# An expert layer whose outputs are added to sums in DRAM by accumulating scatters, with the copy to out issued at the last used tile

## The chip, the cores and the metric

The kernel runs on one core of a Trainium2 chip. The metric is the time of one execution on the device, in microseconds (us). A core has five engines with a queue each: TensorE (PE, matmuls), VectorE (DVE), ScalarE (ACT), GpSimd (POOL) and SyncE (SP, which here only issues DMAs), and 16 DMA engines that all of them share. Engines meet through semaphores: each waits in its own queue's order.

## What is computed

A block of a transformer on x of 4 x 1024 rows of 256: cross attention on a layer norm of x, then a mixture of experts on a layer norm of the result. Cut to what matters here:

```python
x = x + tanh(g_xattn) * cross_attention(layernorm(x), ctx)
h = layernorm(x)
shared = (silu(h @ sw1) * (h @ sw2)) @ sw3                 # 1024 hidden columns
scores = sigmoid(h @ router_w)                             # 16 experts
_, top_idx = top_k(scores + expert_bias, 2)                # 2 experts for each row
gates = scores at top_idx, else 0
routed = sum over e of (silu(h @ w1[e]) * (h @ w2[e])) @ w3[e] * gates[:, e]
x = x + tanh(g_ffn) * (shared + routed)
```

## The kernel before

Two blocks, each with a program for every engine. The first does the attention, the second norm and the router, chunk after chunk (8 chunks of 512 rows, CH, of 4 tiles of 128 rows). It leaves x in SBUF (x_sb), the normed rows in DRAM in two arrangements (xn2_rows, xn2T_cols) and, in SBUF, gate, the product of each row's two scores with tanh(g_ffn).

The second block, which the change is about, has three stages.

Stage one is the shared expert. For each chunk TensorE multiplies xT (a chunk of xn2T_cols) by the weights in three passes of high and low parts, 8 blocks of hidden columns (HT), each counted by h_done; add_outputs on VectorE adds the result to x_sb and counts y_added. In chunk 0 VectorE also ranks the rows of each expert (slots_ready) and finds each tile's expert, tile_e (tiles_ready). Meanwhile GpSimd scatters every row twice into slots_x, a DRAM array of 80 tiles of 128 slots in which each expert has whole tiles, and beside it each slot's home into slot_home: where the tile's output row goes in y_rows, a DRAM array of 2 x 4096 rows and one spare row for each slot. SP's queue carries all loads in a hand-written order: weights w12 of experts 2 to 15, w3 of experts 0 to 7, xT and rows for the chunks, then w12 of experts 0 and 1 (load_w12(slice(0, EARLY)), whose place in SBUF the rows had), the first two tiles xs, and after the last h_done w3 of the rest and homes.

Stage two splits the weights w12 into w12_hi (ScalarE, from the last h_done on, once all of w12 is loaded) and w12_lo (VectorE 11 experts, GpSimd 5).

Stage three runs all 80 tiles in a software pipeline, used or not. In step t TensorE turns xs of tile t+3, multiplies tile t+2 by w12 (up), turns hidden of t+1 and multiplies t by w3 (down); ScalarE casts xsT_hi and computes silu, VectorE makes xsT_lo, hid, hidT and ys, the tile's output. There are two buffers of each. SP loads xs of tile t+2 when tile t has been turned. GpSimd (store_tile) scatters ys to y_rows, for tile t once t-2 has landed (ys_stored). When all tiles have landed, SP loads y_rows back, 512 KB for each chunk and each k of the two, VectorE adds it times gate to x_sb (L1594), and SP stores out.

## Time and profile before

| | us |
|---|---|
| Time, median of 3 runs | 946.49 (940.38 to 947.17) |
| The profiled execution's own time | 946.92 |
| Its span, first to last instruction | 945.1 |
| TensorE busy | 806.5 (85%) |
| VectorE busy | 509.2 (54%) |
| ScalarE busy | 351.6 (37%) |
| GpSimd busy | 304.1 (32%) |

The durations below come from the one profiled execution, whose time is 1.8 us longer than its span. The page has each engine's busy time; what it does not tell is in which stage an engine is the one that the others wait for. For this one goes to the table by stretches of time, to the chain of waits, and to the timelines where one stage hands over to the next.

### The profile page before, as it was taken

Reading aid. Unit: us, or ns where it says so; the run is one execution under the profiler, and the core shown is the slowest. Engines: PE = TensorE matmul, PEld = TensorE weight load, DVE = VectorE, ACT = ScalarE, POOL = GpSimd, SP = SyncE. Lnnn points to the kernel's source line nnn. Section 1 sums busy time; section 2 is a strip of 40 time slices with the busy share of each in tenths; the row PEclk is TensorE's granted clock in tenths of the full one; section 3 lists DMA queues with packets and bytes.
Section 4 is the critical chain, followed back from the end, with each engine's and each line's share of the span. In section 5 each row is a group of like instructions: output and inputs, shape, how many; then the busy total and the mean of one; then the engine's idle time right before and its main releaser. Section 6 shows DMA issues by size and latency. Waiting matters only on the chain.

```text
span 945.1 us, 14571 instructions
## 1 busy us (share of the span) xinstructions
PE 806.5 (85%) x4180; PEld 618.9 (65%) x4181; DVE 509.2 (54%) x1265; ACT 351.6 (37%) x676; POOL 304.1 (32%) x413
## 2 busy tenths in 40 slices
PE   4785999999998873998999999999199999999910
PEld 2453666666665442787888888888088888888800
DVE  1563776776775331563434433434855555555547
ACT  2223667566665632322233323324422222222200
POOL 3001012112201101057572570652524444444410
PEclk9886999999999965899999999999599999999965
DMA  8963557566374202955430230214423232323269
GB/s 140 247 181 111 169 145 205 165 181 198 120 227 150 89 23 72 357 107 99 102 73 17 101 71 30 87 33 139 30 78 99 95 99 95 100 94 100 85 219 336
DMA packets 113525, 119.81 MB, mean 127 GB/s; under 512 B 35293, under 2 KB 91853, under 8 KB 113485
## 3 DMA queue, kind: packets, MB, share of 16 engines
q1 hardware_dynamic: 99192, 99.49, 37.8%
q0 software_dynamic: 8960, 18.92, 6.0%
q10 hardware_dynamic: 5333, 0.90, 0.6%
q8 instruction: 21, 0.34, 0.2%
q14 instruction: 19, 0.16, 0.1%
HBM read 65.82 MB, written 53.14 MB: 126 GB/s over the span
## 4 chain that ended last, share of the span: by engine, by line
PE 43%; DVE 7%; DMA 5%; ACT 2%; issue 2%; SPq 1%; DVEq 1%; POOL 0%; POOLq 0%; ACTq 0%
PE bank L1611 11%; PE bank L1612 11%; PE bank L1613 11%; PE bank L1684 7%; DMA xT<-xn2T_cols 3%; DVE w_lo L1530 2%; PE bank L1661 2%; PE bank L1677 2%; DMA w<-y_rows 1%; DVE x_sb L1519 1%; DVE act_s L1492 1%; DMA y_rows<-ys,tile_home 1%; DVE x_sb L1594 1%; ACT act_hi L1381 1%; DVE act_lo L1495 0%
## 5 line engine op out<-in xcount | busy, mean ns | idle before, releaser
L855 DVE TENSOR_REDUCE mx<-S 128x2 f32<-128x308 f32 x256 | 107.4, 470 | 45.1 <-PE S L1030 43.8
L1340 POOL DMA_INDIRECT y_rows<-ys,tile_home x80 | 78.7, 984 | 134.9 <-DMA y_rows<-ys,tile_home 98.7
L1611 PE MATMUL bank<-xT_hi,s_hi 128*128 128x512 f32 x256 | 102.1, 399 | 4.1 <-DVE act_s L1492 3.1
L1612 PE MATMUL bank<-xT_lo,s_hi 128*128 128x512 f32 x256 | 101.7, 397 | 0.0
L1613 PE MATMUL bank<-xT_hi,s_lo 128*128 128x512 f32 x256 | 100.6, 393 | 0.0
L1492 DVE TENSOR_TENSOR act_s<-act_s,bank 128x512 f32<-128x512 f32 x64 | 44.0, 687 | 103.2 <-ACT act_s L1379 103.1
L687 ACT ACTIVATE probs<-S 128x512 f32<-128x512 f32 x160 | 89.8, 600 | 15.2 <-PE S L1042 7.8
L1320 POOL DMA_INDIRECT slots_x<-w,idx x64 | 66.2, 1034 | 73.7 <-DMA w<-xn_rows 52.3
L1611 PE MATMUL bank<-w_hi,xsT_hi 128*128 x160 | 70.9, 443 | 20.5 <-DVE xsT_lo L1537 20.5
L1379 ACT ACTIVATE act_s<-bank 128x512 f32<-128x512 f32 x64 | 38.3, 598 | 121.8 <-PE bank L1613 121.8
L1684 PE MATMUL bank<-w,hidT 128*128 x320 | 82.5, 380 | 0.4 <-DVE ys L1556 0.4
L1030 PE MATMUL S<-k_st,q_st 96*128 96x308 f32 x256 | 74.3, 374 | 6.4 <-DMA q_st<-query_rows 6.0
L1542 DVE TENSOR_TENSOR hid<-hid,bank 128x256 f32<-128x256 f32 x80 | 33.7, 421 | 82.6 <-ACT hid L1404 82.6
L1611 PE MATMUL bank<-s_hi,act_hi 128*128 128x256 f32 x256 | 72.7, 284 | 2.4 <-DVE x_sb L1519 2.4
L1322 POOL DMA_INDIRECT slot_home<-home_now,idx x64 | 66.1, 1032 | 25.6 <-issue 25.3
L1612 PE MATMUL bank<-s_lo,act_hi 128*128 128x256 f32 x256 | 72.4, 283 | 0.0
L1613 PE MATMUL bank<-s_hi,act_lo 128*128 128x256 f32 x256 | 72.4, 283 | 0.0
L1495 DVE TENSOR_TENSOR act_lo<-act_s,act_hi 128x512 fp32r<-128x512 f32 x64 | 44.4, 693 | 44.0 <-ACT act_hi L1381 44.0
L1404 ACT ACTIVATE hid<-bank 128x256 f32<-128x256 f32 x80 | 30.7, 384 | 95.6 <-PE bank L1613 95.6
L1042 PE MATMUL S<-q_st,k_st 98*128 98x512 f32 x128 | 58.2, 510 | 9.3 <-DVE mx L855 9.3
L1613 PE MATMUL bank<-w_hi,xsT_lo 128*128 x160 | 63.9, 400 | 0.0
L1612 PE MATMUL bank<-w_lo,xsT_hi 128*128 x160 | 63.8, 399 | 0.0
(169 smaller groups left out, 1619.9 us busy)
## 6 DMA issues: line engine op xcount, KB each, us to landing
q_st<-query_rows SPq DMA_DIRECT2D x48, 256.0 KB, 4.5
slots_x<-zeros SPq DMA_DIRECT2D x40, 256.0 KB, 4.4
xs<-slots_x SPq DMA_DIRECT2D x80, 128.0 KB, 2.0
w<-y_rows SPq DMA_DIRECT2D x16, 512.0 KB, 8.2
w<-in_L_ffn_routed_w_dram SPq DMA_DIRECT2D x4, 1792.0 KB, 17.5
x_sb<-in_x_dram SPq DMA_DIRECT2D x8, 512.0 KB, 5.5
query_rows<-qh SPq DMA_DIRECT2D x16, 256.0 KB, 2.0
query_rows<-ql SPq DMA_DIRECT2D x16, 256.0 KB, 2.0
```

The costliest lines, as they stand in the source:

```text
L687: s.activation(probs[:, g % 2, i, :], bank(q, "ST", u)[:], ACT.Exp, scale=SCALE).then_inc(probs_ready, 1)
L855: v.reduce_max(mx[:, t, :, p], bank(q, kind, u)[:, 0:2 * SK].rearrange("p (k i) -> p i k", i=2), AX).then_inc(sa_read, 1)
L1030: mm(bank(q, kind, u)[:, 0:2 * SK], q_st[chunk % 3][0:ROWS, p, t * P:(t + 1) * P], k_st[chunk // 2 % 2][0:ROWS, keys_of(p)[2]], start=True ...
L1042: last = mm(into, keys[:, first:first + 2 * P - 1:2], q_st[q % 3][:, p, :], start=True, stop=True)
L1320: pool.indirect_dma_start(out=x_rows, out_offset=at_slot, in_=rows[i][:, t, :], in_offset=None).then_inc(rows_placed[i], 16)
L1322: pool.indirect_dma_start(out=slot_home, out_offset=at_slot, in_=home_now[i][:, t, k:k + 1], in_offset=None).then_inc(rows_placed[i], 16)
L1340: pool.indirect_dma_start(out=y_rows, out_offset=bass.IndirectOffsetOnAxis(ap=tile_home[i][:], axis=0), in_=ys[i][:], in_offset=None).then ...
L1492: v.tensor_tensor(act_s[m % 4][:], act_s[m % 4][:], bank[2 + m % 2][:], ALU.mult).then_inc(prod_ready, 1)
L1611: mm(out_, lhs_hi, rhs_hi, start=start, stop=False)
L1612: mm(out_, lhs_hi, rhs_lo, start=False, stop=False)
L1613: return mm(out_, lhs_lo, rhs_hi, start=False, stop=stop)
L1684: last = mm(bank[6 + i][:, 0:D], hidT[i][:, r, :], w3[:, bass.ds(e, 1), r, :].rearrange("p o n -> p (o n)"), start=r == 0, stop=r == NR - 1)
```

## The change

y_rows and its reload go. A DRAM array sums takes their place: SP stores each chunk of x_sb, with the shared expert's part added, into it (the base, store_base), and the scatters of the tiles add to it (compute_op=ALU.add) what is now ys times gate. So slot_home holds two words for a slot, home and gate; a slot without a row has a spare row of sums and gate 0. homes lies where x_sb was, and is loaded when all bases have landed; VectorE copies tile_home and multiplies ys by the gate. There are four ys buffers and ys_stored semaphores (YS).

Two tiles of one expert never add to the same row, but tiles of different experts may. So tile t waits for t-2 always, and for t-1 only if its expert is another one: VectorE works out tile_wait, a count for each tile, of which GpSimd loads one into a register for each store. For tiles 1 to 5 the wait for t-1 is fixed. VectorE also counts how often each of the four semaphores rises by used tiles (all_landed). SP waits for these counts and copies sums to out, eight DMAs from DRAM to DRAM, while the unused tiles are still computed. The loads of xs for tile 2 and on are issued by ScalarE in turn_in.

Besides, the rows of a chunk are dealt to partitions in another order (four neighbouring rows in one partition), so that x, the bases and out move in larger pieces, and SP's loop over the chunks is written out.

```diff
+    x_t = x.rearrange("b (c p t) d -> p (b c) t d", p=P, t=CHUNK_TILES)
...
+    slot_home = nc.dram_tensor("slot_home", [TILES * P, 2], I32, kind="Internal").ap()
+    sums = nc.dram_tensor("sums", [T + TILES * P, D], F32, kind="Internal").ap()
...
# SP
-                sp.wait_ge(tiles_ready, 1)
+                sp.wait_ge(tiles_ready, 2)
                 load_w3(slice(0, LATE))
-                with sp.Fori(1, NCH // 2) as j:
+                def store_base(c):
+                    sp.wait_ge(y_added, c + 1)
+                    sp.dma_start(sums_t[:, c], x_chunks[:, c]).then_inc(base_stored, 16)
+
+                for j in range(1, NCH // 2):
                     for i in range(2):
...
+                        if c >= 3:
+                            store_base(c - 3)
...
+                for c in range(NCH - 3, NCH - 1):
+                    sp.wait_ge(h_done, HT * (c + 2))
+                    store_base(c)
                 for i in range(2):
                     sp.wait_ge(rows_placed[i], NCH // 2 * N_SCATTER)
                 load_w12(slice(0, EARLY))
...
                 load_w3(slice(LATE, E))
+                store_base(NCH - 1)
+                sp.wait_ge(base_stored, 16 * NCH)
+                sp.dma_start(homes[:], slot_home.rearrange("(t p) o -> p t o", p=P), allow_slow_non_contiguous=True
                              ).then_inc(homes_loaded, 16)
-                run_tiles(sp, 2, TILES, load_tile)
...
+                counts = [sp.value_load(all_landed[0:1, i:i + 1], min_val=16 * (TOPK * T // P // YS),
+                                        max_val=16 * (TILES // YS)) for i in range(YS)]
+                for i in range(YS):
+                    sp.wait_ge(ys_stored[i], counts[i])
+                    sp.sem_inc(sp_holds, 1)
+                for c in range(NCH):
+                    rows_ = slice(c * CH, (c + 1) * CH)
+                    sp.dma_start(out_rows[rows_, :].rearrange("(p t) d -> p t d", p=P),
+                                 sums[rows_, :].rearrange("(p t) d -> p t d", p=P)).then_inc(out_stored, 16)
# GpSimd
                 def store_tile(t, i):
...
+                    first = isinstance(t, int) and t < YS + 2
+                    if not first:
+                        prior = pool.value_load(tile_wait[0:1, bass.ds(t, 1)], min_val=16, max_val=16 * (TILES // YS))
                     pool.wait_ge(home_ready, t + 1)
                     pool.wait_ge(ys_ready, t + 1)
+                    if first and t >= 1:
+                        pool.wait_ge(ys_stored[(t - 1) % YS], 16 * ((t - 1) // YS + 1))
+                    if not first:
+                        pool.wait_ge(ys_stored[(i - 2) % YS], (t - 2 - (i - 2) % YS) * (16 // YS) + 16)
+                        pool.sem_inc(pool_holds, 1)
+                        pool.wait_ge(ys_stored[(i - 1) % YS], prior)
                     pool.sem_inc(pool_holds, 1)
                     pool.indirect_dma_start(
-                        out=y_rows, out_offset=bass.IndirectOffsetOnAxis(ap=tile_home[i][:], axis=0),
-                        in_=ys[i][:], in_offset=None).then_inc(ys_stored[i], 16)
+                        out=sums, out_offset=bass.IndirectOffsetOnAxis(ap=tile_home[i][:], axis=0),
+                        in_=ys[i][:], in_offset=None, compute_op=ALU.add).then_inc(ys_stored[i], 16)
# ScalarE, turn_in
                     act.wait_ge(xs_turned, t + 1)
+                    if not isinstance(t, int) or t + 2 < TILES:
+                        load_tile(t + 2, i)
                     after(act, up_done, t - 1)
# VectorE, tiles_experts and outputs
-                    v.tensor_scalar(tile_e[:], tile_f[:], float(E - 1), None, ALU.min).then_inc(tiles_ready, 1)
+                    then(v.tensor_scalar(tile_e[:], tile_f[:], float(E - 1), None, ALU.min))
+
+                    then(v.tensor_tensor(same[:, 1:TILES], tile_f[:, 1:TILES], tile_f[:, 0:TILES - 1], ALU.is_equal))
+                    v.scalar_tensor_tensor(tile_wait[:, 1:TILES], same[:, 1:TILES], -16.0, landed[:, YS:YS + TILES - 1],
+                                           ALU.mult, ALU.add).then_inc(tiles_ready, 1)
+                    dve.wait_ge(tiles_ready, 1)
+                    then(v.tensor_scalar(same[:], iota_t[:], end_e[0:1, E - 1:E], None, ALU.is_lt))
+                    then(v.reduce_sum(tile_f[:, 0:YS], same[:].rearrange("p (n i) -> p i n", i=YS), AX))
+                    v.tensor_scalar(all_landed[:], tile_f[:, 0:YS], 16.0, None, ALU.mult).then_inc(tiles_ready, 1)
...
-                    v.tensor_copy(ys[i][:], bank[6 + i][:, 0:D]).then_inc(ys_ready, 1)
+                    v.tensor_copy(tile_home[i][:], homes[:, bass.ds(t, 1), 0]).then_inc(home_ready, 1)
+                    v.tensor_scalar(ys[i][:], bank[6 + i % 2][:, 0:D], gates_in[:, bass.ds(t, 1), 1], None, ALU.mult
+                                    ).then_inc(ys_ready, 1)
```

SP's queue between the shared expert and the tiles, before: the loads of w12 for the first two experts (two issues for w1 and two for w2), which wait for the last scatters (rows_placed), xs for the first two tiles, then w3, which waits for the last h_done, and homes.

```order
L1218 DMA w12<-in_L0_ffn_routed_w1_dram 128x2x256 [waits rows_placed1,rows_placed0]
L1218 DMA w12<-in_L0_ffn_routed_w2_dram 128x2x256
L1218 DMA w12<-in_L0_ffn_routed_w1_dram 128x2x256
L1218 DMA w12<-in_L0_ffn_routed_w2_dram 128x2x256
L1250 DMA xs0<-slots_x 128x256
L1250 DMA xs1<-slots_x 128x256
L1224 DMA w3<-in_L0_ffn_routed_w3_dram 128x8x256 [waits h_done]
L1224 DMA w3<-in_L0_ffn_routed_w3_dram 128x8x256
L1257 DMA homes<-slot_home 128x80x1
```

The same place of the changed kernel:

```order
L1242 DMA sums<-x_sb 128x1024 [waits y_added,h_done] x2
L1225 DMA w12<-in_L0_ffn_routed_w1_dram 128x2x256 [waits rows_placed1,rows_placed0]
L1225 DMA w12<-in_L0_ffn_routed_w2_dram 128x2x256
L1225 DMA w12<-in_L0_ffn_routed_w1_dram 128x2x256
L1225 DMA w12<-in_L0_ffn_routed_w2_dram 128x2x256
L1263 DMA xs0<-slots_x 128x256
L1263 DMA xs1<-slots_x 128x256
L1231 DMA w3<-in_L0_ffn_routed_w3_dram 128x8x256 [waits h_done]
L1231 DMA w3<-in_L0_ffn_routed_w3_dram 128x8x256
L1242 DMA sums<-x_sb 128x1024 [waits y_added]
L1272 DMA homes_4729<-slot_home 128x80x2 [waits base_stored]
```

Two stores of bases, chunks 5 and 6, have come ahead of w12; the second waits for the count of h_done that w3 waits for. The third store and its landing have come ahead of homes.

GpSimd's queue in the loop over the tiles, two stores of it, before (ISA and REGISTER_ALU are waits with a computed count and register arithmetic):

```order
L1336 ISA [waits ys_stored0]
L1336 COPY tile_home0<-homes 128x1
L1337 REGISTER_ALU
L1340 DMA y_rows<-ys0_4706,tile_home0 18432x256 [waits home_ready,ys_ready]
L1336 ISA [waits ys_stored1]
L1336 COPY tile_home1<-homes 128x1
L1337 REGISTER_ALU
L1340 DMA y_rows<-ys1,tile_home1 18432x256 [waits home_ready,ys_ready]
```

And two stores of the changed kernel:

```order
L1344 TENSOR_LOAD tile_wait
L1344 ISA x2
L1345 REGISTER_ALU
L1350 ISA [waits ys_ready,home_ready]
L1354 DMA sums<-ys2_4719,tile_home2 14336x256 [waits ys_stored0,ys_stored1]
L1344 ISA
L1344 TENSOR_LOAD tile_wait
L1344 ISA x2
L1345 REGISTER_ALU
L1354 DMA sums<-ys3_4720,tile_home3 14336x256 [waits ys_stored1,home_ready,ys_ready,ys_stored2]
```

The copy of tile_home has left the queue, and a load of a register from tile_wait has come in; the waits for stores now stand right before the scatter.

ScalarE's queue in the same loop, before:

```order
L188 REGISTER_ALU [waits xs_turned]
L1399 CAST xsT_hi0_4707<-bank0 128x256 [waits up_done]
L1402 REGISTER_ALU
L188 REGISTER_ALU [waits up_done]
L1404 ACTIVATE hid1<-bank3 128x256 [waits hid_turned]
```

And in the changed kernel:

```order
L1411 ISA [waits xs_turned]
L1411 DMA xs0<-slots_x 128x256
L189 REGISTER_ALU
L1419 CAST xsT_hi0_4721<-bank0 128x256 [waits up_done]
L1422 REGISTER_ALU
L189 REGISTER_ALU [waits up_done]
L1424 ACTIVATE hid1<-bank3 128x256 [waits hid_turned]
```

The load of xs stands between the wait for the turned tile and the cast of it.

## Rows read from the trace of the kernel before

**Rows 1.** Windows: stage; busy us (x instructions) of each engine; granted clock, DMA share, GB/s.
```profile
374.00:655.00 281.00, 272.30 (x1505) 235.01 (x1506) 119.22 (x183) 86.43 (x138) 137.06 (x150) 0.98 0.37 99
655.00:690.00 35.00, 12.75 (x65) 10.56 (x64) 27.03 (x24) 18.42 (x24) 16.36 (x6) 0.66 0.48 73
690.00:904.00 214.00, 211.27 (x1093) 174.52 (x1091) 121.73 (x313) 58.35 (x154) 92.90 (x158) 1.00 0.30 95
904.00:945.10 41.10, 0.00 (x0) 0.00 (x0) 26.39 (x64) 0.00 (x0) 0.98 (x1) 0.53 0.94 309
```

**Rows 2.** The chain of waits at the end: start us, us, what.
```profile
904.02 2.45 DMA y_rows<-ys,tile_home
...
929.61 8.40 DMA w<-y_rows
```

**Rows 3.** Windows again: one stretch of the last stage.
```profile
930.00:935.00 5.00, 0.00 (x0) 0.00 (x0) 4.09 (x11) 0.00 (x0) 0.00 (x0) 0.50 1.09 373
```

**Rows 4.** Timeline, the scatters' issues on GpSimd: start, us, [idle before].
```profile
881.48 0.98 POOL L1340 DMA_INDIRECT y_rows<-ys,tile_home  x1 [1.60 <-DMA y_rows<-ys,tile_home]
...
892.16 0.98 POOL L1340 DMA_INDIRECT y_rows<-ys,tile_home  x1 [1.51 <-DMA y_rows<-ys,tile_home]
...
902.02 0.98 POOL L1340 DMA_INDIRECT y_rows<-ys,tile_home  x1 [0.82 <-POOL tile_home L1336]
...
904.02 0.98 POOL L1340 DMA_INDIRECT y_rows<-ys,tile_home  x1 [0.82 <-POOL tile_home L1336]
```

**Rows 5.** Timeline of SP's queue between the stages.
```profile
647.12 1.93 SPq L1218 DMA_DIRECT2D w<-in_L_ffn_routed_w_dram  x4
...
655.15 1.00 SPq L1224 DMA_DIRECT2D w<-in_L_ffn_routed_w_dram  x2
```

**Rows 6.** DMA issues: count, KB each, median us to landing.
```profile
xs<-slots_x SPq DMA_DIRECT2D x80, 128.0 KB, 2.0
...
y_rows<-ys,tile_home POOLq DMA_INDIRECT x80, 2.4
slots_x<-w,idx POOLq DMA_INDIRECT x64, 6.4
...
w<-in_L_ffn_routed_w_dram SPq DMA_DIRECT2D x4, 256.0 KB, 4.0
...
homes<-slot_home SPq DMA_DIRECT2D x1, 40.0 KB, 13.3
```

**Rows 7.** Timeline of the split: ScalarE's casts, TensorE's first matmul.
```profile
657.03 15.24 ACT L1393 CAST w_hi<-w 128x1024 fp32r<-128x1024 f32 x16
...
682.49 0.79 PE L1611 MATMUL bank<-w_hi,xsT_hi 128*128 x1 [20.45 <-DVE xsT_lo L1537]
```

**Rows 8.** The chain of waits, chunk 0 to 2 of the shared expert.
```profile
412.35 0.20 DVE tile_e L1475
...
413.99 25.28 DMA xT<-xn2T_cols
...
442.93 0.43 PE bank L1612
...
446.16 0.23 PE bank L1611
```

**Rows 9.** SP's line 1250, issues: ns min/median/max, first and last start.
```profile
L1250 SPq DMA_DIRECT2D xs<-slots_x x80: 332/333/5136, 649.1 to 888.6; - x80
```

**Rows 10.** Timeline of one step in the tiles.
```profile
705.73 0.42 DVE L1537 TENSOR_TENSOR xsT_lo<-bank,xsT_hi 128x256 fp32r<-128x256 f32 x1 [0.20 <-ACT xsT_hi L1399]
...
706.72 0.38 ACT L1404 ACTIVATE hid<-bank 128x256 f32<-128x256 f32 x1 [1.02 <-PE bank L1613]
...
707.74 0.48 PE L1611 MATMUL bank<-w_hi,xsT_hi 128*128 x1
```

**Rows 11.** TensorE's line 1655, the register load of a tile's expert.
```profile
L1655 PEldq TENSOR_LOAD <-tile_e x112: 296/302/495, 681.5 to 899.7; - x112
```

**Rows 12.** The page's line on DMA packets.
```profile
DMA packets 113525, 119.81 MB, mean 127 GB/s; under 512 B 35293, under 2 KB 91853, under 8 KB 113485
```

## What was predicted before the changed kernel ran

> **What bounds the kernel now.** I read the table by stage first [rows 1]. From 374 to 655 us (shared expert) and from 690 to 904 us (80 tiles of the routed experts) TensorE is busy 97 and 99% of the time; between them lie 35 us in which VectorE splits the weights, and after 904 us lie 41 us without one matmul. The chain of waits [rows 2] says what these are: the last scatter into y_rows takes 2.45 us from 904.02 us, then the reloads of y_rows (8.40 us for the last on the chain), the additions and the stores of out follow to 945.1 us. The DMA engines are full there, 1.09 of their time at 373 GB/s [rows 3]. In the tiles a step takes (892.16 - 881.48) / 4 = 2.67 us [rows 4], set by TensorE. So a gain can come from the last 41 us, and a loss from whatever makes a tile, or the stage between, longer.
>
> **What goes at the end.** Evaluating the reference's router on its own inputs gives 3220, 330, 3432, 29, 163, 298, 452 and 268 rows for the experts that get any, so 26+3+27+1+2+3+4+3 = 69 used tiles; tiles 69 to 79 hold nothing, but are computed. Before, nothing of the output moves until tile 79 has landed, at 904.02 + 2.45 = 906.5 us. Now the sums are complete when tile 68 has landed. Tile 68's scatter stands two steps before the row at 881.48 us (tile 70, counted back from 79), so at about 876.1 us. Behind it eight DRAM to DRAM copies of 512 KB move 4.19 MB, against 12.6 MB (8.4 read from y_rows, 4.2 stored) before. No row shows a copy from DRAM to DRAM. At the rate of rows 3 it takes 4.19 / 0.373 = 11.2 us; if each byte read and written shares that rate, 22.5 us. I take 15, nearer the first, because it is the engines that rows 3 show full. The time from tile 68's issue to the loop's old end is 906.5 - 876.1 = 30.4 us, so the copies lie beside the unused tiles at either price, and what ends last is the tile loop: 945.1 - 906.5 = **38.6 us removed**. (The Trainium skill, "DMA: Bandwidth & Descriptors", section "Latency and other measured facts", has 207 GB/s for a copy between HBM tensors; by that figure I would estimate 20 us, still inside the 30.4. No row here shows such a copy.)
>
> **Between the stages: +4.7 us.** SP runs in order. Before, it loads the weights of experts 0 and 1 (four issues, 1.93 us) at 647.12 us, 8 us before the shared expert's last h_done, which its load at 655.15 us waits for [rows 5]. Now the store of chunk 6's base, with its wait for that same h_done, stands ahead of them. So: 655.2 + 0.4 for the store's issue + 1.9 for the four + 4.0 to land [rows 6] = 661.5 us, and somewhat later with 0.5 MB of base ahead in the queue; say 662. ScalarE's first w_hi waits for all of w12; it began at 657.03 us [rows 7], so it comes 5.0 us later. VectorE's addition of chunk 7 no longer waits 0.3 us after its first piece, which gives 0.3 back. The rest, w_lo until the matmul at 682.49, follows in one piece. Bounds: 4.2 us (no queueing) and 7.0 us (the base at half the rate of rows 3, 2.8 us, wholly ahead). TensorE already falls to its lower clock in this stage, a mean of 0.66 in rows 1, and idles 20.45 us before the matmul of rows 7; idling longer costs nothing more.
> The homes' load (13.3 us before [rows 6]) now waits for the last base: y_added at about 666, landed by 672, homes by 685. VectorE needs them at its first output, 691.3 + 5 us. Covered by 11 us; if it were not, each us late is one us of PE.
>
> **In chunk 0 of the shared expert: +1.1 us.** Five more small VectorE steps stand between tile_e and tiles_ready, 0.20 us each [rows 8], and SP's load of xT for chunk 2 waits for that. This load is on the chain: 25.28 us, behind which TensorE restarts, at 442.93 us still with 0.43 us between matmuls and at 446.16 us with 0.23. I pass the delay on whole; bounds 0 (the queue is full anyway) and 1.5. GpSimd's third copy of 0.2 us in each chunk and the bases ahead of the rows in SP's queue push the last scatter from 647 to about 650 us, still before 655: nothing. The x loads in pieces of 4 KB, and the 8 byte homes in as many pieces as the 4 byte ones, I cost at nothing; the first could give 0.5 us.
>
> **The steady tile step: 0.** (a) ScalarE issues the load of xs, 0.33 us on SP [rows 9], call it 0.45 with register work, ahead of the cast to xsT_hi. VectorE's xsT_lo, which waits for that cast, runs from 705.73 to 706.15, and TensorE takes the pair in its next up, at 707.74 [rows 10]: 1.6 us of slack, and silu comes at 706.72, after the delayed cast has ended. (b) VectorE's four operations take 1.7 of 2.67 us; copying tile_home adds 0.2. (c) GpSimd at its fastest issues every 904.02 - 902.02 = 2.00 us [rows 4]. It loses the 0.19 copy and gains a register load, 0.30 us on TensorE's sequencer [rows 11], some register work and one wait more: I estimate 2.4 us, under 2.67. (d) An accumulating scatter: a plain one lands in 2.4 us; adding must also read the rows, and the nearest read is xs, 2.0 us [rows 6]. So 2.4 to 4.4, and I take 3.4; no row shows one. Store t waits for store t-2: 3.4 + 0.8 (the idle before the last issue, rows 4) = 4.2 us of 5.34. It holds up to 4.5 us.
>
> **Where a store waits for the one before:** tiles 1 to 5, and the eight changes (tiles 26, 29, 56, 57, 59, 62, 66, and 69 as first unused). There the issues stand 4.2 us apart instead of 2.67: 1.5 us of lag each, of which 0.3 us per other tile is made good. The four buffers let VectorE run until the lag is about 10.7 - 0.8 - 3.4 = 6.5 us. Tiles 1 to 5 build at most 7.5, long gone by tile 26; the six changes from 56 to 69 leave about 5 at tile 68 and some 3 at the last. TensorE feels none of it, but the end does: **+2.9 us** (0 to 6), and **+1.0 us** (0 to 2) as the last landing is longer.
>
> **The copies against the small transfers: +2 us.** They start at 876.1 + 5.8 + 5 + 3.4 = 890.3 us and fill the engines until 905 while xs and the scatters go on. Under load a scatter took 6.4 us in the median instead of 2.4 [rows 6]. An xs load has about 3 us in reserve, the stores have their buffers. I take 2, bounds 0 and 14 (second rival).
>
> **Sum.** 946.9 (the profiled execution, with a span of 945.1; the median of the runs is 946.5, 0.4 under) - 38.6 + 4.7 + 1.1 + 2.9 + 1.0 + 2.0 = **920.0 us**.
>
> **Rivals.**
> *The small costs vanish (15%).* If adding lands like a plain store and the copies disturb nothing, the last three terms are 0: 914 us. For it: the engines are busy only 0.30 of the time in the tiles [rows 1].
> *The copies starve the tiles (22%).* Each copy is 16 pieces of 32 KB, where all but 40 of the 113525 packets now are under 8 KB [rows 12]. If a small transfer must let one such piece pass for each of its own eight rows per engine, an xs load issued early in the copies lands with their end. TensorE then stands for 15 - 3 = 12 us, and restarts at its lower clock (3 us at half pace in rows 8, so 2 us or so): 918 + 14 = 932 us. Against it: the copies could leave TensorE's last tiles alone if the lag makes them late. (The Trainium skill, same page, section "Queues, rings and completion order", says that an engine takes turns between queues packet by packet, which is this rule; rows 6 show that sharing costs, not how the turns go.)
> *The store chain sets the pace: slower (6%).* Place: GpSimd's wait for store t-2. It decides from a landing of 4.5 us on; at 7 us, near the loaded scatter of rows 6, a step is (7 + 0.8) / 2 = 3.9 us, 1.2 longer on 70 tiles: 920 + 84 = 1004. It passes the time before at a landing of 5.3 us. At 4.8 to 5.2 us it gives 929 to 943, which I count in the next.
> *A little of it, or GpSimd's instructions at over 2.67 us (7%).* A register load on GpSimd of 0.7 instead of 0.3 us makes a step 2.8: +10 us, 930.
> *The copies don't start early (2%),* if the counts held all 80 tiles: 906.5 + 5.8 + 4 + 17 + 1.8 = 935.
> My forecast has 48%.
>
> **Range and chances.** The forecast with its bounds goes from 912 to 926, the starving to 936; 912 to 936 leaves out the slow chain and some of the middle. Under 937 us (faster by over 1%, which is about what a measurement can tell from no change) lie all but the slow chain and the tail of the middle cases: 0.89; within 1%: 0.06; slower: 0.05.
>
> **What would show it.** Last matmul at about 908 to 911 us; first out copy at 888 to 892, last landed before 908; w_hi's first cast at 662; the accumulating scatter's landing at 3.4; TensorE's step at 2.67 to 2.70 in the tiles. Wrong if TensorE has idle time in the tiles that a DMA or VectorE's ys ends, or if the copies end after the tiles.

## The result, and the profile after

The changed kernel took **934.62 us** in the median of 4 runs (931.72 to 936.25), the kernel before 945.91 us beside it (4 runs, 940.38 to 947.17): a ratio of **0.9886**, 95% interval 0.9853 to 0.9919. Run again on a second chip it took 930.8 us against 938.0, ratio 0.9916 (0.9891 to 0.9941). So it is faster by about 1%, where 2.8% was forecast. The profiled execution took 936.25 us, with a span of 934.5 us.

Windows of the profile after, columns as in [rows 1]:

```profile
690.00:880.00 190.00, 186.84 (x967) 154.07 (x967) 121.54 (x346) 52.03 (x138) 102.20 (x66) 1.00 0.57 93
895.00:900.00 5.00, 1.04 (x6) 0.66 (x4) 0.00 (x0) 0.53 (x2) 0.42 (x1) 1.00 0.93 290
900.00:905.00 5.00, 0.00 (x0) 0.00 (x0) 0.07 (x1) 0.00 (x0) 0.00 (x0) 0.58 1.07 335
905.00:910.00 5.00, 3.98 (x10) 3.17 (x11) 2.26 (x8) 0.38 (x1) 1.54 (x1) 0.50 0.65 142
```

From 690 to 880 us TensorE is busy 98% of the time, 99 before [rows 1]. From 896 to 906 us it stands still, while the DMA engines are full (0.93 and 1.07 of their time). In that standstill the granted clock falls to a mean of 0.58, and when the work resumes it is 0.50, the lower level of 1.2 GHz. The DMA engines are busy 0.57 of the time in the tiles, where it was 0.30 before [rows 1], at nearly the same GB/s. Of the 41 us without a matmul at the end [rows 1], 15 remain, after 919 us.

The stores, on GpSimd's timeline (start, us, idle before). First of the tiles 0 to 5, of which each from 1 on waits for the one before it, then tile 68 (887.37), the first unused tile, 69 (891.99), and the last:

```profile
693.47 1.62 POOL L1354 DMA_INDIRECT sums<-ys,tile_home  x1 [18.29 <-DVE ys L1586]
698.09 1.57 POOL L1354 DMA_INDIRECT sums<-ys,tile_home  x1 [3.00 <-DVE ys L1586]
...
717.50 1.54 POOL L1354 DMA_INDIRECT sums<-ys,tile_home  x1 [3.37 <-DVE ys L1586]
```

```profile
887.37 1.55 POOL L1354 DMA_INDIRECT sums<-ys,tile_home  x1 [1.42 <-DVE ys L1586]
891.99 1.54 POOL L1354 DMA_INDIRECT sums<-ys,tile_home  x1 [3.07 <-DVE ys L1586]
...
905.69 1.54 POOL L1354 DMA_INDIRECT sums<-ys,tile_home  x1 [10.27 <-DVE ys L1586]
...
926.46 1.54 POOL L1354 DMA_INDIRECT sums<-ys,tile_home  x1 [0.87 <-issue]
```

Their issue and landing, and the same of the copies into out (ns min/median/max of an issue; us from issue to landing):

```profile
L1354 POOL DMA_INDIRECT sums<-ys,tile_home x80: 1544/1548/1623, 693.5 to 926.5; - x80
...
DMA to landing us min/median/max: 3.6/3.9/15.2
```

```profile
L1281 SPq DMA_DIRECT2D out_dram<-sums x8: 572/602/798, 891.6 to 896.1; - x8
...
DMA to landing us min/median/max: 4.4/8.6/13.1
```

Before, the issue took 0.98 us [rows 4] and the landing 2.4 us [rows 6]. Adding makes them 1.55 and 3.9 us. Two stores, of tiles 69 and 70, took 12.74 and 15.2 us to land, while the eight copies, 4.19 MB, were moving. The first on the chain of waits:

```profile
891.99 12.74 DMA sums<-ys,tile_home
```

VectorE waited for it with its output of tile 73, which takes the same buffer, and TensorE for VectorE. The store of tile 71 waits for it too, two tiles back: it goes out at 905.69 us, though the timeline above puts its 10.27 us down to VectorE. The two timelines:

```profile
904.93 0.15 DVE L1585 COPY tile_home<-homes 128x1 int32 x1 [11.68 <-DMA sums<-ys,tile_home]
```

```profile
906.02 0.79 PE L1629 MATMUL bank<-w_hi,xsT_hi 128*128 x1 [9.98 <-DVE xsT_lo L1565]
```

Between the stages, the queue of SP, then the first cast and the first routed matmul, which answer to [rows 5] and [rows 7]:

```profile
650.74 0.32 SPq L1242 DMA_DIRECT2D sums<-x_sb  x1
651.15 2.36 SPq L1225 DMA_DIRECT2D w<-in_L_ffn_routed_w_dram  x4
653.55 0.94 SPq L1263 DMA_DIRECT2D xs<-slots_x  x2
654.53 1.06 SPq L1231 DMA_DIRECT2D w<-in_L_ffn_routed_w_dram  x2
```

```profile
657.48 1.99 ACT L1408 CAST w_hi<-w 128x1024 fp32r<-128x1024 f32 x2 [4.76 <-DMA w<-in_L_ffn_routed_w_dram]
```

```profile
682.95 0.79 PE L1629 MATMUL bank<-w_hi,xsT_hi 128*128 x1 [20.41 <-DVE xsT_lo L1565]
```

The last thing to end is a DRAIN, the instruction with which GpSimd leaves the block. It lasts from 926.2 to 934.3 us (ns, then the start). The trace of the kernel before has it too, from 903.9 to 912.9 us, beside the reloads:

```profile
L1213 POOLq DRAIN  x1: 8064/8064/8064, 926.2 to 926.2; - x1
```

```profile
L1206 POOLq DRAIN  x1: 8995/8995/8995, 903.9 to 903.9; - x1
```

### The profile page after: what moved, and what is told of

Same layout as the page of the kernel before. It is cut to its first block, busy times and chain, and to the rows that moved or that the text cites. A ratio compares the mean times of both kernels' runs of the same rounds, so it can differ in the third digit from the quotient of the medians.

```text
span 934.5 us, 14604 instructions
## 1 busy us (share of the span) xinstructions
PE 808.0 (86%) x4180; PEld 618.7 (66%) x4181; DVE 501.9 (54%) x1286; ACT 351.5 (38%) x676; POOL 332.3 (36%) x344
## 3 DMA queue, kind: packets, MB, share of 16 engines
q0 software_dynamic: 16640, 18.95, 12.6%
## 4 chain that ended last, share of the span: by engine, by line
PE 37%; DMA 10%; DVE 7%; issue 2%; ACT 2%; POOLq 1%; SPq 0%; DVEq 0%; POOL 0%; ACTq 0%
PE bank L1629 10%; PE bank L1630 10%; PE bank L1631 10%; DMA sums<-ys,tile_home 9%; PE bank L1702 4%; DVE w_lo L1558 2%; DVE x_sb L1547 1%; PE bank L1679 1%; PE bank L1695 1%; DVE act_s L1520 1%; ACT act_hi L1396 1%; ACT act_s L1394 1%; DVE act_lo L1523 0%; DMA w<-in_L_ffn_routed_w_dram 0%; POOLq L1344 0%
## 5 line engine op out<-in xcount | busy, mean ns | idle before, releaser
L1354 POOL DMA_INDIRECT sums<-ys,tile_home x80 | 123.8, 1548 | 129.0 <-DVE ys L1586 79.0
L1419 ACT CAST xsT_hi<-bank 128x256 fp32r<-128x256 f32 x80 | 29.7, 372 | 110.8 <-PE bank L1679 110.8
L1523 DVE TENSOR_TENSOR act_lo<-act_s,act_hi 128x512 fp32r<-128x512 f32 x64 | 44.5, 696 | 44.0 <-ACT act_hi L1396 44.0
L1396 ACT CAST act_hi<-act_s 128x512 fp32r<-128x512 f32 x64 | 39.8, 621 | 62.9 <-DVE act_s L1520 62.1
```

Source lines behind the costliest of these rows:

```text
L1354: pool.indirect_dma_start(out=sums, out_offset=bass.IndirectOffsetOnAxis(ap=tile_home[i][:], axis=0), in_=ys[i][:], in_offset=None, comput ...
```

## The experiments

Twelve runs were made on three chips, in batches of four that shared a chip and its runs of the kernel before (medians 937.9, 938.0 and 940.6 us). Ratios are against these. The diffs are against the changed kernel unless said otherwise. The profiled executions of the changed kernel and its variants start their shared expert anywhere from 376.7 to 381.8 us, so I compare stretches counted from the first routed matmul.

### The two kernels once more

> The changed kernel once more, on the chip of the other experiments, as the base that they are compared with. If the standstill at the copies and its landing of 12 us belong to the kernel, this run shows them again: last matmul at 917 to 920, end of the last tiles at 930, a time of about 928 to 936, ratio 0.985 to 0.995 against the kernel before. If they were an accident of one execution (the rival), last matmul near 908 and 920 us. For chunk 2 of the shared expert: if the change moved its transfer (one theory, from the profiled run alone), its load of the turned activations lands in 13 us as in the profiled run and TensorE doesn't wait at 439 to 446; if it varies from one execution to the next, as I think, the start of that block moves by some us between this run and the first.

> The kernel before once more, for one question: 4.5 us of the changed kernel's profile came in chunks 0 to 2 of the shared expert, where the kernel before waited for the load of the third chunk until 439 (25.3 us landing) and for a 413.99 start. If that wait belongs to the kernel before, this run has it again (a landing of about 25 us, TensorE idle 3 us there). If it is an accident of one execution, the landing is nearer 13 and the first routed matmul comes 3 to 4 us earlier in this run, and the time is about 938.

The changed kernel: 930.8 us, ratio 0.9916 (0.9891 to 0.9941), span 929.9. The kernel before: one run, 936.85 us, span 935.1. This pair is the ruler for the rest. Of the changed kernel: its first cast, first routed matmul, the stores of tiles 68, 69 and 79, and the waits in the tiles (in total, times, longest, us):

```profile
655.33 4.83 ACT L1408 CAST w_hi<-w 128x1024 fp32r<-128x1024 f32 x5 [5.43 <-DMA w<-in_L_ffn_routed_w_dram]
```

```profile
680.77 0.79 PE L1629 MATMUL bank<-w_hi,xsT_hi 128*128 x1 [20.37 <-DVE xsT_lo L1565]
```

```profile
884.20 1.55 POOL L1354 DMA_INDIRECT sums<-ys,tile_home  x1 [1.34 <-DVE ys L1586]
888.54 1.54 POOL L1354 DMA_INDIRECT sums<-ys,tile_home  x1 [2.79 <-DVE ys L1586]
...
921.91 1.54 POOL L1354 DMA_INDIRECT sums<-ys,tile_home  x1 [0.40 <-issue]
```

```profile
DVE tile_home L1585 <- DMA sums<-ys,tile_home: 27.2, 16, 11.7
...
PE bank L1629 <- DVE xsT_lo L1565: 11.9, 3, 10.0
```

And of the kernel before, the same places (866.31 is tile 68, 894.23 tile 79):

```profile
647.79 15.24 ACT L1393 CAST w_hi<-w 128x1024 fp32r<-128x1024 f32 x16
```

```profile
673.26 0.79 PE L1611 MATMUL bank<-w_hi,xsT_hi 128*128 x1 [20.47 <-DVE xsT_lo L1537]
```

```profile
866.31 0.99 POOL L1340 DMA_INDIRECT y_rows<-ys,tile_home  x1 [1.54 <-DMA y_rows<-ys,tile_home]
...
894.23 0.98 POOL L1340 DMA_INDIRECT y_rows<-ys,tile_home  x1 [0.82 <-POOL tile_home L1336]
```

The standstill belongs to the changed kernel: VectorE's longest wait for a store is 11.7 us, TensorE's 10.0 us. The last matmul ends at 916.1 us. The wait at chunk 2 of the shared expert [rows 8] doesn't belong to the kernel before: in this run it is absent, as I had expected. TensorE's waits there are 2.4 us in seven pieces, 1.8 and 0.8. The first routed matmul came even 9.2 us earlier than in the first profile, not 3 to 4. On the first chip three of the four runs of the kernel before took over 945 us, where this chip's median is 938.0; whether that wait was in all three isn't known, as one was profiled. So the forecast's shared-expert term has to be read from this pair alone.

### No copy beside the tiles

> The changed kernel, with the eight copies to out held back until the stores of all 80 tiles have landed (the unused ones too). My theory: in the changed kernel the copies starve the accumulating stores (the one issued at 891.99 us took 12.74 us to land, the median is 3.9), the four ys buffers are full, VectorE and with it TensorE stand for 10 us; without that TensorE's last matmul comes at about 907 instead of 919 us, the last store lands at about 920, and then the copies take 13 us alone: 934 us in all, the same as the changed kernel, so the early copy buys nothing. Rival: TensorE's standstill at 896 to 906 us has another cause (the xs loads, or GpSimd's own pace); then it stays and the time is 934 + 13 = 947 us.

```diff
-                counts = [sp.value_load(all_landed[0:1, i:i + 1], ...) for i in range(YS)]
                 for i in range(YS):
-                    sp.wait_ge(ys_stored[i], counts[i])
-                    sp.sem_inc(sp_holds, 1)
+                    sp.wait_ge(ys_stored[i], 16 * (TILES // YS))
```

933.5 us, ratio 0.9948 (0.9923 to 0.9974), span 931.5, where 934 was expected. The standstill is gone, as the theory had it. GpSimd's timeline at tiles 68 and 79, SP's copies, and the waits:

```profile
882.84 1.55 POOL L1351 DMA_INDIRECT sums<-ys,tile_home  x1 [1.48 <-DVE ys L1583]
...
911.44 1.54 POOL L1351 DMA_INDIRECT sums<-ys,tile_home  x1 [1.20 <-DMA sums<-ys,tile_home]
```

```profile
915.37 5.35 SPq L1278 DMA_DIRECT2D out_dram<-sums  x8
```

```profile
DVE tile_home L1582 <- DMA sums<-ys,tile_home: 21.8, 20, 2.9
...
PE bank L1626 <- DVE xsT_lo L1562: 3.5, 3, 1.6
```

Without copies beside them the last eleven tiles take 911.44 - 882.84 = 28.6 us, against 921.91 - 884.20 = 37.7 with them (before: 27.9), and VectorE waits for no store longer than 2.9 us. The copies alone take from 915.37 to SP's end at 931.2 us, 15.8 us. Without them the kernel would end 8.0 us after its last store, at 919.4 instead of 931.5: 12.1 us is what the early start can hide, and 9.1 to 9.3 of them are paid back by the tiles. What is left of it is 0.0032 of the time, 3 us of the 8 that the whole change gains in that ratio. The intervals of the two ratios, from two chips, overlap, so these 3 us rest on the profiles' stretches.

### Smaller pieces, and fewer copies in flight

> The changed kernel, with each of the eight copies taking 128 pieces of 4 KB (each 32 KB apart) instead of 16 pieces of 32 KB; the bytes are the same. If the DMA engines take turns between queues piece by piece, a store's eight rows per engine wait for eight pieces of 4 KB instead of 32 KB: the longest landing falls from 12.7 to some 6 us, TensorE's standstill from 10 to under 3 us, and the time to about 926 us. Rival: what the stores wait for is bandwidth or memory that both share; then the landing and the 934 us stay.

```diff
-                    sp.dma_start(out_rows[rows_, :].rearrange("(p t) d -> p t d", p=P),
-                                 sums[rows_, :].rearrange("(p t) d -> p t d", p=P)).then_inc(out_stored, 16)
+                    sp.dma_start(out_rows.rearrange("(n c t) d -> c n (t d)", c=NCH, t=4)[c],
+                                 sums[0:T, :].rearrange("(n c t) d -> c n (t d)", c=NCH, t=4)[c]).then_inc(out_stored, 16)
```

929.1 us, ratio 0.9895 (0.9846 to 0.9945), where 926 was expected. The longest landing of a store fell to 8.2 us (some 6 expected) and TensorE's standstill to 4.9 (under 3 expected). So the size of the pieces counts, by less than I thought; the time alone doesn't tell this kernel from the changed one.

> The changed kernel with one edit: a copy is issued only when the one two before it has landed, pieces of 32 KB as before. If the queue ahead of a store is what makes it late (my theory), the longest store landing falls from 12.7 us to 4 to 7 us, the last matmul from 919 to 908 to 912, the time to 922 to 926. If the size of the pieces is what counts (rival, from the run with 4 KB pieces), a store still lands after 10 us or more and the time is 931 to 934. If the copies take longer for the pacing, their last landing moves from 905 to 910 to 918, which stays hidden as the last tile ends after it.

```diff
+        copied = [sem(f"copied{i}") for i in range(2)]
...
+                    if c >= 2:
+                        sp.wait_ge(copied[c % 2], 16 * (c // 2))
                     sp.dma_start(out_rows[rows_, :].rearrange("(p t) d -> p t d", p=P),
-                                 sums[rows_, :].rearrange("(p t) d -> p t d", p=P)).then_inc(out_stored, 16)
+                                 sums[rows_, :].rearrange("(p t) d -> p t d", p=P)).then_inc(copied[c % 2], 16)
...
```

929.3 us, ratio 0.9892 (0.9838 to 0.9947), again some 3 us over what was expected, with the last matmul at 913.5. The longest landing of a store was 7.0 us, at the edge of the 4 to 7 that the queue theory gave and far from the 10 of its rival, and VectorE's longest wait for one 5.5 us; the size of the pieces alone isn't it.

The next three kernels have the 4 KB pieces and, besides, the load order of the next part (w1/w2 first). "The same" in the first expectation is the kernel of the second, which is without a limit on the copies.

> The same with only one copy in flight: each is issued when the one before has landed. A copy alone takes about 4 us, so eight take some 32 us, and 36.6 us are there between tile 68's landing and the end. If the queue ahead of a store is what costs (my theory), stores land in 5 us or less, the time from tile 68's store to its last one is 30 us against 28.6 without copies, and the time is 916 to 918. If the sharing itself costs, whatever the queue (rival), it costs about as much as unlimited, now for longer: 919 to 923.

```diff
+                    if c >= 1:
+                        sp.wait_ge(out_stored, 16 * c)
```

(with the 4 KB pieces, and the load order of the next part). 920.4 us, ratio 0.9783 (0.9733 to 0.9833), span 917.4. This is the best kernel that computes all of it, but the time is 2 us over the expected 916 to 918 and falls in the rival's 919 to 923. The stores land as the queue theory had it (5.5 us at most, against 5), while the stretch from tile 68 to tile 79 is 32.9 us, not 30. Of the 9.1 us that the copies cost this stretch in the changed kernel, 4.3 remain with next to nothing queued: the queue is part of the price, and sharing at all may be the rest. The copies' issues and landings, and the waits:

```profile
L1283 SPq DMA_DIRECT2D out_dram<-sums x8: 490/491/627, 881.1 to 911.2; - x8
...
DMA to landing us min/median/max: 3.8/4.3/4.8
```

```profile
DVE tile_home L1587 <- DMA sums<-ys,tile_home: 22.4, 16, 4.3
...
PE bank L1631 <- DVE xsT_lo L1567: 5.5, 3, 2.6
```

> Pieces of 4 KB and the early w1/w2 load first, without the limit on copies in flight. From tile 68's store to the end of the span it was 39.6 us with 4 KB pieces alone and 41.9 with the limit as well; tile 68's store stands at 878 with the load first. If the two edits add up: span 917.6, time about 919. If the limit helped after all (rival): 922 or more.

This one is the 4 KB pieces with that load order: 922.8 us, ratio 0.9824 (0.9767 to 0.9882), span 920.8. The expected 919 rests on a misreading: 39.6 us counts from the store of tile 69, at 888.09 us. From tile 68's, at 883.22, it is 44.5 us to the end of the span, and 878 + 44.5 = 922.5, so the two edits add up to nearly what they gave.

> Together: the early w1/w2 load ahead of the two base stores, pieces of 4 KB in the copies, and no more than two copies in flight. If the transfers of the tiles stand behind what the copies have queued (my theory), the queue ahead of a store is now at most 1 MB, some 3 us, so the longest wait of VectorE for a store falls from 12 us to below 5 us, the last matmul comes at 902 to 905, the last store at 909 to 912, and the time is 917 to 920 (4.5 us from the load, 10 from the copies). If what hurts is the bandwidth in total, not the queue (rival), pacing changes nothing beyond the 4 KB pieces: 925 (929 less the 4.5 of the load).

And this adds two in flight to it: 921.6 us, ratio 0.9815 (0.9771 to 0.9859), where 917 to 920 was expected and 925 by the rival; VectorE's longest wait is 5.4 us, not below 5. Side by side, each from its one profiled execution (us; the last column is of the timed runs):

| copies | longest landing of a store | VectorE's longest wait for a store | TensorE's longest standstill in the tiles | store 68 to store 79 | ratio |
|---|---|---|---|---|---|
| before | 3.5 | - | none | 27.9 | 1 |
| after all tiles | 4.4 | 2.9 | 1.6 | 28.6 | 0.9948 |
| as changed | 14.5 | 11.7 | 10.0 | 37.7 | 0.9916 |
| 4 KB pieces | 8.2 | 6.6 | 4.9 | 36.6 | 0.9895 |
| two in flight | 7.0 | 5.5 | 3.8 | 33.9 | 0.9892 |
| *with w1/w2 first:* as changed | 13.4 | 12.3 | 10.6 | 38.4 | 0.9856 |
| 4 KB | 9.3 | 7.0 | 5.3 | 36.6 | 0.9824 |
| 4 KB, two in flight | 6.8 | 5.4 | 3.7 | 34.0 | 0.9815 |
| 4 KB, one in flight | 5.5 | 4.3 | 2.6 | 32.9 | 0.9783 |

Among the kernels whose copies run beside the tiles, the landing, the two waits and the stretch come in the same order in each half: both the size of a piece and the bytes queued set how long one small transfer stands. That is what one would expect of an engine that takes turns between its queues at packet boundaries (the Trainium skill, "DMA: Bandwidth & Descriptors", section "Queues, rings and completion order"); the traces agree in direction, and don't show the turns. The stretch of eleven tiles shrinks by less than the longest wait. With 4 KB pieces the changed kernel's one gap of 12.1 us, between the stores of tiles 70 and 71, becomes two of 6.8 and 6.4 us, and with one copy in flight the copies last longer, from 881 to 915 us. The intervals of the ratios overlap within each half of the table; what tells the kernels apart is the waits.

### The early load ahead of the base

> The changed kernel, with the loads of w12 for experts 0 and 1 ahead of the stores of the bases of chunks 5 and 6 in SP's queue, where they stood in the kernel before. By the prediction's term the first w_hi then comes 1.9 us after the last h_done, as before, instead of 6.3 us, and everything behind moves up by 4.4 us: 930 us. Rival: the gain is eaten by the bases and homes landing later, or by the splits; then 934 us.

```diff
-                for c in range(NCH - 3, NCH - 1):
-                    sp.wait_ge(h_done, HT * (c + 2))
-                    store_base(c)
                 for i in range(2):
                     sp.wait_ge(rows_placed[i], NCH // 2 * N_SCATTER)
                 load_w12(slice(0, EARLY))
+                for c in range(NCH - 3, NCH - 1):
+                    sp.wait_ge(h_done, HT * (c + 2))
+                    store_base(c)
```

925.2 us, ratio 0.9856 (0.9799 to 0.9913), where 930 was expected; against the changed kernel's 0.9916 that is 5.6 us less, for an expected 4.4. SP's queue, the first cast and the first routed matmul:

```profile
634.90 1.92 SPq L1225 DMA_DIRECT2D w<-in_L_ffn_routed_w_dram  x4
636.92 11.01 SPq L1242 DMA_DIRECT2D sums<-x_sb  x2
```

```profile
649.48 5.78 ACT L1408 CAST w_hi<-w 128x1024 fp32r<-128x1024 f32 x6
```

```profile
674.95 0.79 PE L1629 MATMUL bank<-w_hi,xsT_hi 128*128 x1 [20.47 <-DVE xsT_lo L1565]
```

The last cast of the shared expert begins at 649.28 us in the changed kernel's second run and w_hi at 655.33, 6.05 us later. Before (647.26, 647.79) and here (648.95, 649.48) it is 0.53 us. So the two base stores, put ahead of a load, cost 5.5 us, and a change of order gives them back.

### A plain store

> The changed kernel with plain scatters instead of accumulating ones: it leaves out the addition, so that out holds the last written of base and expert outputs. It prices the addition alone. If the addition is what lengthens GpSimd's issue (1.55 instead of 0.98 us) and the landing (3.9 instead of 2.4 us), both go back to the old values, no store lags at a change of expert beyond 0.5 us, tile 68 lands at about 881 instead of 891 us, TensorE's standstill is at most 6 us, and the time is 915 to 920 us. Rival: the issue takes 1.55 us for another reason (four semaphores, the other destination); then the lag stays and the time is over 925 us.

```diff
-                        in_=ys[i][:], in_offset=None, compute_op=ALU.add).then_inc(ys_stored[i], 16)
+                        in_=ys[i][:], in_offset=None).then_inc(ys_stored[i], 16)
```

This kernel leaves the addition out: routed rows replace the sums. One run, 925.09 us, where 915 to 920 was expected. Issue, landings by line of the DMA list, and the two longest DMAs on the chain of waits (start, us):

```profile
L1354 POOL DMA_INDIRECT sums<-ys,tile_home x80: 957/959/987, 693.8 to 914.3; - x80
```

```profile
sums<-ys,tile_home POOLq DMA_INDIRECT x80, 2.4
```

```profile
884.50 14.10 DMA xs<-slots_x
...
910.89 2.40 DMA sums<-ys,tile_home
```

From the first routed matmul to tile 68's store it takes 194.1 us, against 203.4 with the addition and 193.1 before: the addition is what makes the stores late, some 9 us. The end misses its range because the copies starve this kernel as well, now through a load of xs that took 14.10 us; TensorE stood 7.5 us for it. So the standstill isn't a matter of accumulating stores.

The addition fills the DMA engines too. The page's line on the queue of GpSimd's DMAs (packets, MB, share of the 16 engines' span), with the addition and without:

```profile
q0 software_dynamic: 16640, 18.95, 12.6%
```

```profile
q0 software_dynamic: 8960, 18.95, 5.9%
```

The bytes are the same; the packets are nearly twice as many and take twice the time. From 690 to 880 us the engines are busy 0.30 of the time in this kernel, as in the kernel before, and 0.57 in the changed one. So this is what took their idle time in the tiles.

### GpSimd's DRAIN

Both kernels start from the one with 4 KB pieces and w1/w2 first. The second leaves out the stores of the last four tiles.

> Pieces and load as in the first of this batch, plus one wait of GpSimd for its last four stores before its block ends. In every run GpSimd's DRAIN at the end of its block takes 8 to 9 us from its last issue. If that is a fixed price that begins when the DRAIN begins (one theory), the end moves by the landing of the last store, 3.9 us: about 923. If the DRAIN is counted from the last issue, so that 4 of its 8 us are the store's own landing (rival), it shrinks to about 4 us and the end stays: about 919.

```diff
                 run_tiles(pool, YS + 2, TILES, store_tile, 2 * YS)
+                for i in range(YS):
+                    pool.wait_ge(ys_stored[i], 16 * (TILES // YS))
```

> Pieces and load as before, and the stores of the last four tiles left out (tiles 76 to 79 are unused for these inputs and go to spare rows, so the output stays whole; for other inputs they could be used). If GpSimd's last issue plus 8 us of DRAIN is what ends the kernel, the end comes as much earlier as the last issue, 4 steps of 2.3 to 2.6 us: 909 to 911. If the tile loop or the copies end it (rival), the last matmul (902 to 905) and its VectorE work remain and the gain is the same or less; if none of it is on the path: 919.

```diff
-                run_tiles(pool, YS + 2, TILES, store_tile, 2 * YS)
+                run_tiles(pool, YS + 2, TILES - YS, store_tile, 2 * YS)
...
-                    sp.wait_ge(ys_stored[i], 16 * (TILES // YS))
+                    sp.wait_ge(ys_stored[i], 16 * (TILES // YS - 1))
```

With the wait: one run, 926.43 us, over the 923 and the 919 of both theories. The last store and the DRAIN of this kernel, and the DRAIN of the same kernel without the wait:

```profile
915.45 1.54 POOL L1354 DMA_INDIRECT sums<-ys,tile_home  x1 [1.37 <-DMA sums<-ys,tile_home]
```

```profile
L1213 POOLq DRAIN  x1: 4932/4932/4932, 919.6 to 919.6; - x1
```

```profile
L1213 POOLq DRAIN  x1: 7750/7750/7750, 912.8 to 912.8; - x1
```

Neither theory fits whole. The DRAIN shrinks from 7.75 to 4.93 us once the last store has landed, so part of it runs beside that landing; but it ends 9.1 us after the last issue instead of 7.5. What stays is 4 to 5 us beyond the landing. With the plain store, which lands 1.5 us sooner, the DRAIN is longer, 9.1 us, so what its length comes from stays open. Without the last four stores: 913.5 us, ratio 0.9713 (0.9662 to 0.9763), where 909 to 911 was expected. Counted from the first routed matmul, the last issue comes 9.3 us earlier than with them, and the end of the span 9.4. The last store and its DRAIN are the end of the kernel, one to one.

## Why the prediction missed

The direction and the mechanism of the gain were right; the size was not: 920.0 us against 934.6. The forecast made the change worth 26.9 us, the runs 11.3 on the one chip and 7.2 on the other. The 934.6 us lie inside the stated range of 912 to 936, at the end where the copies starve the tiles. On the ruler of the two kernels run again (spans 935.1 and 929.9):

| term of the sum | forecast | measured | from |
|---|---|---|---|
| the end after the last landing goes | -38.6 | -38.4 | 935.1 - (894.23 + 2.45) |
| w1/w2 behind the base, and chunk 0 | +5.8 | +7.5 | first routed matmul, 680.77 - 673.26 |
| store lag at the last tile | +2.9 | +10.9 | first matmul to store 79 without copies, 231.9, against 221.0 before |
| copies against small transfers | +2.0 | +9.3 | the same stretch as changed, 241.1, against 231.9 |
| last landing | +1.0 | +5.5 | last issue to end, 8.0, against 2.45 |
| sum | -26.9 | -5.2 | |

**What goes at the end: right.** The copies of tile 68's sums started at 891.6 us, forecast 888 to 892. Alone they take 15.8 us, forecast 15. The Trainium skill's 207 GB/s ("DMA: Bandwidth & Descriptors", section "Latency and other measured facts") was measured at row pitches of 512 KiB; here rows are contiguous and the same bytes pass at 4.19 MB / 15.8 us = 265 GB/s, so the measurement decides.

**Between the stages: the load right, chunk 0 by another path.** Of the 7.5 us, 5.5 are the load behind the base (forecast 4.7, bounds 4.2 to 7.0) and 2.0 are there by the last cast of the shared expert: 0.5 from before its first matmul (378.73 against 378.19), 1.5 within it, where TensorE waits 1.2 us for VectorE behind the longer chain to tiles_ready. The forecast of 1.1 us for chunk 0 came near this by luck: its path was SP's load of xT for chunk 2, and neither kernel waits for that load when run again. The first profile of the changed kernel has w_hi at 657.48 us, not 662, since its shared expert ended 4.4 us sooner (650.74 against 655.15 us at the last h_done).

**The steady tile step: right.** From 730 to 845 us TensorE is busy 115.0 of 115 us in both kernels, and the landing of 3.9 us lies in the bounds of 2.4 to 4.4 and under the 4.5 from which the slow chain of stores would decide. GpSimd's fastest step is 1.85 us, below my 2.4.

**Where a store waits for the one before: the first failed step.** I took 4.2 us between such issues. They are 4.5 to 5.2 apart for tiles 1 to 5, since the landing is 3.9 and what follows it 0.8 or more. By tile 5 the stores were 10.2 us later against the first matmul than in the kernel before (33.5 against 23.3 us), over the 6.5 us that I had worked out as what four buffers hold (and my own 7.5 for these tiles was over it already). "TensorE feels none of it" is what fell: it stood 1.9 to 3.4 us between 690 and 730 in the kernels with the addition, and not at all with a plain store. Even with no copy beside the tiles its last matmul ends 5.3 us later against the first routed one than before (223.9 against 218.6 us). Nor was the lag long gone by tile 26: 4.1 us were left at tile 25. At tile 55 3.7 us remain, and the five changes of expert from tile 56 to 66 add 6.7, 1.3 each net of what is recovered, so that 10.4 us stand at tile 68 where I had about 5.

**The copies against small transfers: the second.** I took 2 us of bounds 0 and 14, and gave the starving 22%. It is what happened, at 932 us forecast for it. That this is so near 934.6 is partly luck, as its price of 14 us was 9.3 and the two other terms made up the rest. It came through another door: not a load of xs but the store of tile 69, which held VectorE's buffer for tile 73. With a plain store it came through the load of xs, as the rival had it. I had weighed the price by the loaded scatter of 6.4 us [rows 6] and by a reserve in VectorE's buffers that the changes of expert had already used up: in the first profile, from 885 to 892 us, VectorE waits for a store before each of three outputs (1.58, 0.18 and 0.79 us). I had also counted on DMA engines that are busy only 0.30 of the time in the tiles; with the addition they are busy 0.57. The rule in the rival, one piece of 32 KB for each row of a store, was mine. By the Trainium skill ("DMA: Bandwidth & Descriptors", section "Queues, rings and completion order") an engine drains a whole packet, typically some 9 to 17 descriptors, before it turns to another queue. Pieces of an eighth the size brought the longest landing from 14.5 to 8.2 us, so it doesn't go in proportion to the piece, and no trace here shows the turns.

**The last landing: the third, and the one that could have been read.** I let the kernel end with the last store's landing. GpSimd's DRAIN begins at 903.9 us in the trace of the kernel before and takes 8.995 us, hidden by the reloads. The row stood there and I hadn't asked what the removed work covered: 903.9 + 9.0 = 912.9 us is where that trace would have ended without the reloads, not 906.5. That is 6.4 us in that execution, and 5.5 on the ruler above, where I had allowed 1.0.

The three terms miss by 8.0, 7.3 and 4.5 us, together 19.8 of the 21.7. All of them lie behind the engine that I had judged free: GpSimd became the last to finish, so every us of store lag came out at the end.

Each stretch here comes from one execution of its kernel. Where a stretch was taken twice it agreed within 1.4 us: from tile 68 to tile 79, 39.1 and 37.7 us in the changed kernel, 27.9 and 27.9 before.

## What to carry to other kernels

When a stage at the end is removed or moved, list everything that it covered, the closing DRAIN of each engine included, and let the end be the latest of them. A big transfer started early isn't hidden because its bytes fit: ask which small transfer, started during it, someone waits for within its length, and keep few bytes queued at a time. Where stores must wait for one another, compare their real spacing with what the buffers hold at the place where such waits come in a row, and put no store that waits ahead of a load in an in-order queue.

## What the runs showed of the hardware

- An indirect store of 128 rows of 1 KB that adds took GpSimd 1.55 us to issue and 3.9 us to land; the same without the addition 0.96 and 2.4 us. The addition raised the packets of GpSimd's queue from 8960 to 16640 and the DMA engines' busy share in the tiles from 0.30 to 0.57, for the same bytes.
- GpSimd's DRAIN at the end of a block began with the last store's issue (0.1 to 0.3 us before its recorded start) and lasted 9.0 to 9.1 us with a plain store and 7.6 to 8.1 with one that adds (8.06 us long after the copies had landed, 8.05 with copies starting in the middle of it), and still 4.93 us when all stores had landed. ScalarE's took 0.41 us, SP's 0.01.
- Eight copies of 512 KB from DRAM to DRAM moved 4.19 MB in 15.8 us with nothing beside them; beside them a store of 128 KB took up to 15.2 us to land instead of 3.9, and a load of 128 KB 14.10 instead of 2.5. With one copy in flight, in pieces of 4 KB, no store took over 5.5 us or held VectorE over 4.3.
